# One kernel of four layers: 14 unrolled steps in place of 24 looped ones for two covariance square roots, the two matrices in turn, and two linear layers of the last stage multiplied into one

### What is the reference?

```
c_cov = xg xg^T / M + eps I          # L1: per group of 16 channels; the same for the style images
whitening = c_cov ** (-1/2)          # by eigh
coloring  = s_cov ** (+1/2)
out = coloring @ whitening @ xc + s_mu
...
fused = silu(combined @ ff_w1.T + ff_b1) @ ff_w2.T + ff_b2      # L2
final = fused @ out_w.T + out_b
final = group_norm(final, post_g, post_b) + residual
```

### Which lines change?

The whitening iteration gets 14 steps with factors of their own, worked out by `root_factors` when the program is built. The loop is unrolled. Both matrices have their own banks and semaphores, the two are issued in turn, and the way back from PSUM to `yz` is now one ACT copy of 256 columns for each matrix. The scale factors left out of each step come back in the last multiplication (`gain * gain`).

In closing, `c_w2` and `c_out` are multiplied once in setup (`w23`, and the biases into `b23`), so that `w2` and `w3` become one step `w23` at `w3`'s place; `f2` goes. `load` and `silu` move three units later.

```diff
-ROOT_STEPS = 24
+LEAST_ROOT, TOP_SHARE, CLOSE = 1e-4, 0.65, 1e-6
...
+def root_factors():
+    low, high, out = LEAST_ROOT, 1.0, []
+    while high - low > CLOSE:
...
 def whiten(nc, M, shared, mean, cov, move, offset):
+    factors, gain, take = root_factors(), 1.0, []
+    for first, third in factors:
+        take.append(-gain * gain * third / first)
+        gain *= first / 2.0
+    last = len(factors) - 1
...
-            with dve.Fori(0, ROOT_STEPS) as k:
-                dve.wait_ge(zy_made, k + 1)
+            for k in range(last + 1):
                 for s in range(2):
-                    nc.vector.scalar_tensor_tensor(out=t[:, s, :], in0=p_t[:, P * s:P * s + P], scalar=-0.25, in1=three[:, :],
-                                                   op0=ALU.mult, op1=ALU.add).then_inc(t_ready, 1)
-                dve.wait_ge(yz_made, k + 1)
-                nc.vector.tensor_copy(yz[:, :, :, :].rearrange("p s y c -> p (s y c)"), p_yz[:, :]).then_inc(yz_ready, 1)
+                    dve.wait_ge(zy_made[s], k + 1)
+                    nc.vector.scalar_tensor_tensor(out=t[:, s, :], in0=p_t[s][:, 0:P], scalar=take[k], in1=M["ident"],
+                                                   op0=ALU.mult, op1=ALU.add).then_inc(t_ready[s], 1)
...
+        @block.scalar
+        def _(act):
+            for k in range(last + 1):
+                for s in range(2):
+                    act.wait_ge(yz_made[s], k + 1)
+                    nc.scalar.activation(yz[:, s, :, :].rearrange("p y c -> p (y c)"), p_yz[s], ACT.Copy).then_inc(yz_ready[s], 1)
...
-            with pe.Fori(0, ROOT_STEPS) as k:
-                pe.wait_ge(yz_ready, k + 1)
+            for k in range(last + 1):
                 for s in range(2):
-                    mm = nc.tensor.matmul(p_t[:, P * s:P * s + P], yz[:, s, 1, :], yz[:, s, 0, :], start=True, stop=True)
-                mm.then_inc(zy_made, 1)
-                pe.wait_ge(t_ready, k * 2 + 2)
+                    pe.wait_ge(yz_ready[s], k + 1)
+                    nc.tensor.matmul(p_t[s][:, 0:P], yz[:, s, 1, :], yz[:, s, 0, :], start=True, stop=True).then_inc(zy_made[s], 1)
                 for s in range(2):
+                    pe.wait_ge(t_ready[s], k + 1)
                     for part in range(2):
...
-        add(start - 37, "load", b)
-        add(start - 34, "silu", b)
+        add(start - 34, "load", b)
+        add(start - 31, "silu", b)
         for half in range(2):
-            add(start - 32 + half + PIECE, "w2", b, half)
-            add(start - 29 + half + PIECE, "w3", b, half)
+            add(start - 29 + half + PIECE, "w23", b, half)
...
-                if kind == "w2":
+                if kind == "w23":
                     pe.wait_ge(s_ready, b + 1)
-                    nc.tensor.matmul(bank_of(n), M["c_w2"], half_of(s[p], step[2]), start=True, stop=True).then_inc(st_full, 1)
-                if kind == "w3":
-                    pe.wait_ge(st_free, st_n["w2", b, step[2]])
-                    nc.tensor.matmul(bank_of(n), M["c_out"], half_of(f2[p], step[2]), start=True, stop=True).then_inc(st_full, 1)
+                    nc.tensor.matmul(bank_of(n), w23, half_of(s[p], step[2]), start=True, stop=True).then_inc(st_full, 1)
...
+                nc.tensor.matmul(folded, M["c_w2"], M["c_out"], start=True, stop=True).then_inc(product_made, 1)
+                nc.tensor.matmul(carried, M["c_out"], V["c_ff_b2"], start=True, stop=True).then_inc(product_made, 1)
...
+                dve.wait_ge(product_made, 2)
+                nc.vector.tensor_copy(w23, folded).then_inc(setup_made, 1)
+                dve.wait_ge(product_made, 3)
+                nc.vector.tensor_tensor(b23, carried, V["c_out_b"], ALU.add).then_inc(setup_made, 1)
```

More of the change, by code:

```diff
@@ L872, in _ @@
             nc.tensor.matmul(gram[0][:, 0:P], apart_t[:, :], apart_t[:, :], start=True, stop=True).then_inc(end_gram, 1)
-def whiten(nc, M, shared, mean, cov, move, offset):
+def root_factors():
+    low, high, out = LEAST_ROOT, 1.0, []
+    while high - low > CLOSE:
+        top = max(((high * high + high * low + low * low) / 3.0) ** 0.5, TOP_SHARE * high)
+        raw = [s * (3.0 * top * top - s * s) for s in (low, high, top)]
+        b = 2.0 / (raw[2] + min(raw[:2]))
+        out.append((3.0 * top * top * b, b))
+        low, high = b * min(raw[:2]), b * raw[2]
+    return out
+def whiten(nc, M, shared, mean, cov, move, offset):
+    factors, gain, take = root_factors(), 1.0, []
[3 more added lines that the diff above has]
+    last = len(factors) - 1
     with ExitStack() as ctx:
@@ L894, in whiten @@
         t = sb("t", [P, 2, P])
-        p_trace, p_t, p_yz, p_end = [shared["bank_pairs"][i // 2][:, i % 2, :] for i in range(4)]
-        setup, diagonal_ready, trace_ready, first_ready = sem("setup"), sem("diagonal_ready"), sem("trace_ready"), sem("first_ready")
-        zy_made, t_ready, yz_made, yz_ready = sem("zy_made"), sem("t_ready"), sem("yz_made"), sem("yz_ready")
+        p_trace, p_end = [shared["bank_pairs"][2][:, i, :] for i in range(2)]
+        p_t, p_yz = [[shared["bank_pairs"][n][:, i, 0:2 * P] for i in range(2)] for n in range(2)]
+        setup, diagonal_ready, trace_ready = sem("setup"), sem("diagonal_ready"), sem("trace_ready")
+        zy_made, t_ready, yz_made, yz_ready = ([sem(f"{name}{s}") for s in range(2)] for name in ("zy_made", "t_ready", "yz_made", "yz_ready"))
         ratio_ready, root_ready, product, moved, offset_made = (
@@ L1336, in closing_steps, with closing @@
     return [step for _, _, step in sorted(at)]
-def closing(nc, M, V, shared, half_b1, ff_in, h_in, out, scratch):
+def closing(nc, M, V, shared, half_b1, w23, b23, ff_in, h_in, out, scratch):
     zero, ident, ones = (shared[n] for n in ("zero", "ident", "ones"))
     steps = closing_steps()
-    st_n = numbered(steps, w2=1, w3=1, qk=1, score=2)
+    st_n = numbered(steps, w23=1, qk=1, score=2)
     mr_n = numbered(steps, group=1, bound=1, v=1, pair=1, turn=1, dsum=1)
@@ L1577, in _ @@
                     nc.scalar.activation(th[p][:, :], ff[p][:, :], ACT.Tanh, bias=half_b1, scale=0.5).then_inc(th_ready, 1)
[L1578 to L1581, removed]
-                    nc.scalar.activation(half_of(f2[p], step[2]), bank_of(st_n[step]), ACT.Identity, bias=V["c_ff_b2"]).then_inc(st_free, 1)
-                if kind == "w3":
+                if kind == "w23":
                     if b > 1:
@@ L1586, in _ @@
                     act.wait_ge(st_full, st_n[step])
-                    nc.scalar.activation(half_of(fin[p], step[2]), bank_of(st_n[step]), ACT.Identity, bias=V["c_out_b"]).then_inc(st_free, 1)
+                    nc.scalar.activation(half_of(fin[p], step[2]), bank_of(st_n[step]), ACT.Identity, bias=b23).then_inc(st_free, 1)
                 if kind == "factors":
@@ L1658, in _ @@
                     if b > 1:
-                        dve.wait_ge(st_full, st_n["w2", b - 2, 1])
+                        dve.wait_ge(st_full, st_n["w23", b - 2, 1])
                     nc.vector.scalar_tensor_tensor(out=s[p][:, :], in0=th[p][:, :], scalar=1.0, in1=u[p][:, :],
@@ L1662, in _ @@
                 if kind == "stats":
-                    dve.wait_ge(st_free, st_n["w3", b, 1])
+                    dve.wait_ge(st_free, st_n["w23", b, 1])
                     norm_statistics(nc, dve, g, p, fin[p], image(b), gn_step, begun)
@@ L1843, in program @@
         most = [made[:, 10:11], made[:, 11:12]]
+        b23, w23 = made[:, 12:13], sb("w23", [P, P])[:, :]
         M = {n: wt[0:rows, a:b] for n, (rows, a, b) in at.items()}
@@ L1900, in program @@
         with nc.cleanup_on_exit():
-            closing(nc, M, V, shared, half_b1, scratch["ff"], scratch["h"], out, scratch)
+            closing(nc, M, V, shared, half_b1, w23, b23, scratch["ff"], scratch["h"], out, scratch)
 def kernel(**inputs):
```

34 lines of the change are left out of this document (16 added, 18 removed).

### What did one profiled run look like?

One profiled execution on the slowest core, in us unless ns is written; L12 is line 12 of the kernel. 1 busy time (PEld: TensorE's weight loads), 2 busy tenths in 40 slices (PEclk: granted clock), 3 DMA queues, 4 the chain that ended last, 5 costly groups with the idle time before them and its releaser, 6 DMA issues. The chain is left out here.

```text
span 4893.0 us, 69363 instructions
## 1 busy us (share of the span) xinstructions
PE 4230.3 (86%) x25808; PEld 1221.5 (25%) x25808; DVE 3664.8 (75%) x4203; ACT 3122.5 (64%) x5565; POOL 1554.2 (32%) x862
## 2 busy tenths in 40 slices
PE   3999989999996767399999999999999999678888
PEld 1212122122112633122222222222222222123332
DVE  5999999999993347677777777777777777277774
ACT  1888888888886235177776667676777667334443
POOL 1011111011000023143334444444433443346666
PEclk6999999999998988599999999999999999889999
DMA  2222313213211124211111111111111110111211
GB/s 59 57 45 60 64 45 72 52 45 73 54 40 49 61 96 168 55 38 47 45 45 47 47 44 33 38 32 47 47 47 45 45 39 17 40 57 65 75 54 55
DMA packets 144278, 261.91 MB, mean 54 GB/s; under 512 B 58192, under 2 KB 58192, under 8 KB 143824
## 3 DMA queue, kind: packets, MB, share of 16 engines
q1 hardware_dynamic: 143952, 257.61, 20.1%
HBM read 155.13 MB, written 85.13 MB: 49 GB/s over the span
## 5 line engine op out<-in xcount | busy, mean ns | idle before, releaser
L664 DVE TENSOR_REDUCE c_mx<-banks 128x2 f32<-128x1024 f32 x1280 | 1529.6, 1222 | 479.4 <-PE banks L470 302.8
L562 ACT ACTIVATE c_e<-banks 128x512 f32<-128x512 f32 x2560 | 1388.1, 594 | 655.0 <-PE banks L496 330.8
L664 DVE TENSOR_REDUCE a_mx<-banks 128x2 f32<-128x1024 f32 x1024 | 1217.2, 1221 | 140.1 <-PE banks L462 130.0
L562 ACT ACTIVATE a_e<-banks 128x512 f32<-128x512 f32 x2048 | 1110.9, 594 | 223.7 <-PE banks L486 203.2
L511 PE MATMUL banks<-a_e,a_vs 128*32 128x512 f32 x4096 | 560.9, 620 | 0.2 <-ACT a_e L562 0.2
L511 PE MATMUL banks<-c_e,c_vs 128*32 128x512 f32 x4096 | 546.3, 605 | 0.0
L409 POOL TENSOR_TENSOR c_esum<-c_e,c_esum 128x1024 f32<-128x1024 f32 x224 | 527.1, 2353 | 42.8 <-ACT c_e L562 21.9
L462 PE MATMUL banks<-a_stack 48*128 48x512 f16 x2048 | 389.4, 397 | 91.8 <-DVE a_mx L664 48.7
L462 PE MATMUL banks<-c_stack 48*128 48x512 f16 x2048 | 385.1, 393 | 92.9 <-DVE c_mx L664 69.0
L486 PE MATMUL banks<-a_stack 50*128 50x512 f16 x2048 | 405.8, 393 | 53.2 <-ACT a_e L562 49.4
L486 PE MATMUL banks<-c_stack 50*128 50x512 f16 x2048 | 398.5, 386 | 25.2 <-ACT c_e L562 17.2
(11 more groups left out here) (320 smaller groups left out, 4627.6 us busy)
## 6 DMA issues: line engine op xcount, KB each, us to landing
a_stack<-q_halves SPq DMA_DIRECT2D x96, 128.0 KB, 3.6
a_stack<-k_halves SPq DMA_DIRECT2D x96, 128.0 KB, 6.8
c_stack<-q_halves SPq DMA_DIRECT2D x96, 128.0 KB, 4.6
c_stack<-k_halves SPq DMA_DIRECT2D x96, 128.0 KB, 6.4
a_res<-in_x SPq DMA_DIRECT2D x16, 512.0 KB, 4.0
a_xin<-in_x SPq DMA_DIRECT2D x16, 512.0 KB, 4.5
q_halves<-a_parts SPq DMA_DIRECT2D x16, 512.0 KB, 3.0
k_halves<-a_parts SPq DMA_DIRECT2D x16, 512.0 KB, 2.8
```

What stands on the lines that cost most here:

```text
L562: nc.scalar.activation(e[q % 4][:, 2 * i + h, :], bank_of(n - 1 + h), ACT.Exp).then_inc(st_free, 1)
L664: nc.vector.tensor_reduce(mx[j % 2][:, :, i, qc, half], slot[:, :, :], AX.X, ALU.max).then_inc(mr_free, 1)
```

### What were the times without the change?

| | before |
|---|---|
| median of 3 runs | 4891.36 us |
| the profiled execution | 4894.81 us, its span 4893.0 us |
| busy: PE / DVE / ACT / POOL | 86% / 75% / 64% / 32% of the span |
| granted TensorE clock, mean | 0.947 |
| whitening loop (first product to the product behind it) | 1656.2 to 1757.6 us |
| closing (first DMA to the end) | 4245.4 to 4893.0 us |

### Faster or slower?

The kernel now needs 1.8% less time.

The changed kernel takes 4802.44 us (median of four runs, 4796.94 to 4810.56); the kernel before took 4892.51 beside it (four runs, 4887.98 to 4895.34). The ratio of the runs is 0.9818, 95% interval 0.9801 to 0.9835: 90 us less, where 95.5 were forecast. The profiled execution took 4803.89 us with a span of 4802.1, 90.9 less than the span before.

The account below looks back on a forecast made before the run. No engine bounds the whole: whitening is a latency chain, and in closing PE and DVE alternate. -60.2 - 31.5 - 4.5 + 0.7 = -95.5 us, giving 4796 from the median; range 4783 to 4812 (0.62), 8 in 10 from 4775 to 4828.

Parts of the forecast that it names:

- Whitening: Whitening loop: 14 steps of 2.74 us plus a slow start, 41.1 us against 101.3, so -60.2 us.
- the slow start: Start of whitening: the stretch at half clock adds 2.5 us, against 2.24 in the old loop.
- Setup: Setup: two more products and two DVE instructions that nothing hides, +0.7 us, ends 0.3 and 1.4.
- Steady closing: Eleven steady turns of closing: 34.5 us each against 37.38, so -31.5 us.
- The model turn: Closing: an old turn of 31.35 us without silu, `w2`, `w3` or statistics, plus 1.72 and 1.44, gives 34.5.
- The silu at nothing: Steady closing: the silu's 1.97 us on DVE fits into 2.29 us of idle time in front of `dsum`.
- Lead-in: Closing before its first score: one load and one silu leave the chain, -4.5 us, ends 0 and 8.
- Rival 1: Steady closing: the clock takes back the gain, turns of 37.6 us, whole 4828 us; chance 0.14.
- Rival 2: Whitening: the two matrices overlap badly, step 3.9 us, stage 57 instead of 41, whole 4812; chance 0.11 beyond the range.
- Rival 5: Steady closing: PE stays at half clock, turns near 61 us, closing about 290 us longer, kernel slower; chance 0.02.

### Why was the prediction right, and where not?

The difference of the two spans by stages: whitening -60.1, setup +0.6, unchanged stages +2.3, lead-in +4.5, eleven turns -38.1, the rest 0; sum -90.9.

- *Whitening, -60.2 forecast, -60.1 measured.* The step (2.74 against 2.75 us), the copy on ACT (0.40 against 0.383), the slow start (2.5 us, in a stage of 41.1 against 41.23) held. The 24 steps in the new order and the 14 in the old bear out the model of a step, not only its sum. That the sum came to 0.1 us is closer than the stage repeats (40.6 to 41.8).
- *Setup, +0.7 forecast.* DVE's memsets start at 10.40 instead of 9.76 us: +0.64. In the other traces they start at 9.61 to 10.14 with the old setup and at 10.35 to 10.91 with the new.
- *Steady closing, -31.5 forecast, -38.1 measured.* The model turn (the old turn without silu and w2, plus 1.72 for `w23`, plus 1.44 for the statistics) gives 34.5 us; nearly all measured turns are 34.15 to 34.25, and one of 31.25 behind the lead-in lowers the mean to 33.92. The changed kernel has the model turn too (31.21, from 4671.63), so the two additions together measure 34.16 - 31.21 = 2.95 us instead of 3.16; which of them is too large is not shown. The silu at nothing, with 0.3 us to spare, held, if barely: DVE's copy for `dsum` starts at 4521.14, 0.1 us behind the end of PE's products for it, and PE waits 0.33 us for it, where it waited 0.54 in the model turn (at 4784.09). And part of the gain goes with the clock: three of the eleven old turns took 39.6 us at 0.91, 3.1 more than most, 0.85 us in the mean, and no new one does.
- *Lead-in, -4.5 forecast, +4.5 measured.* The step that failed is "so a load's 3.82 us and `d_s` (1.22) leave that chain once or twice". Its beginning came: the first `stack` is issued 41.0 us after the first load instead of 42.15, the third image's `hb` 55.4 instead of 58.3. But the first turn, forecast some 5 us nearer, did not move (75.71 against 75.6), and the silu did not leave: it moved among the maxima behind that turn, where PE waited 4.49 us for it. The forecast named this as the doubt ("DVE is also nearly full there") and did not price it; its range for the lead-in, a gain of 0 to 8 us, should have held a loss.
- *Rival 1, the clock.* It did not come: 0.95. The rule cited there from the Trainium skill, "TensorE: Matmul & The Clock Gate", section "A second HAM failure mode: psum-queue depth-cycling", describes in part what the rows show, PE falling to half clock behind a wait and rising again in each turn. By the rule that loses throughput. In the two kinds of turn with the statistics moved it loses time only where PE and not DVE sets the pace.
- *Rival 2* fell with PE at 37.41 of 41.23 us busy.
- *Rival 5.* Its turn of 61 us does not follow from its row (31.75 us of PE doubled are 63.5); only the 290 us behind it rest on it.

That the total came within 5 us is in part luck: two errors of opposite sign, -6.6 in the turns and +9 in the lead-in, and 2.3 us of scatter in stages that no edit touched.

### What carries over to other kernels?

A turn of the old kernel that already lacks the work to be removed is a better model of the new turn than the sum of the removed durations: the removed products of `w2`, 1.72 us, were worth 0.67 with the silu moved and 2.20 without. When a step is moved in a software pipeline, price its new place in the fill as well as in the steady part, because what hides it there (here POOL's wait for `dsum`) does not exist before the pipeline is full. And test two edits that touch the same waits apart as well as together, since their gains need not add.

### What was not expected of the hardware?

- The clock's low stretch moves rather than goes. In the same program, turns of 32.48 and 34.04 us differ by where PE runs at half clock, at one mean granted clock of 0.95.
- A DVE instruction of 128x2 took 3.96 us (0.22 in ten of the eleven steady turns) while POOL worked through two instructions in a row, and one of 128x1 took 2.30 us in ten of those turns under one (0.15 without).
- The stages ahead of whitening, the same in every run but for 0.6 us, ended up to 31 us apart (1642.0 to 1673.1 us) in the fourteen traces, about as far as the repeated times of one kernel spread (4874.63 to 4911.01 us in thirteen runs of the kernel before). Both go with the granted clock: 0.96 against 0.93 ahead of whitening, and 0.952 against 0.940 in those two runs.
